# Offsets of a graph attention layer as three bfloat16 parts, and a later wait for a bias

### Which function is being tuned?

```python
h = (x @ W).reshape(N, H, C)
al_s = jnp.einsum('nhc,hc->nh', h, a_src)
al_d = jnp.einsum('nhc,hc->nh', h, a_dst)
e = jax.nn.leaky_relu(al_s[src] + al_d[dst], NEG_SLOPE)
m = jax.ops.segment_max(e, dst, num_segments=N)
ex = jnp.exp(e - m[dst])
denom = jax.ops.segment_sum(ex, dst, num_segments=N)
alpha = ex / (denom[dst] + 1e-16)
msg = h[src] * alpha[:, :, None]
out = jax.ops.segment_sum(msg, dst, num_segments=N)
out = out.reshape(N, H * C) + bias      # then elu
```

### What does the change do?

The offsets are split into three bfloat16 parts (the rounded value, the rounded remainder, the remainder of that), for the first two groups of tiles on POOL and for the last on DVE. The 24 columns are turned as bfloat16 and copied as 24 rows; the selector has 24 rows and ones at the three parts of one offset, so one product adds them up. The selector is now made on POOL in `edge_maxima`, no longer by DVE in the counting. ACT's wait for the bias moves to its first use. The second layer uses `by_diag` and stays as it was.

```diff
         dve.tensor_scalar(key, key, -1.0, 0.5, ALU.mult, ALU.add).then_inc(self.keys_made, 1)
-        dve.tensor_copy(s.sel[:, :, :], s.ident[0:8, 0:8].unsqueeze(2).to_broadcast([8, 8, P]))
...
+        left = sb("left", [P, NT, 8], F32)
+        parts = sb("parts", [P, NT, 3, 8], BF16)
+        fold = sb("fold", [3 * 8, 8], F32)
...
+        PART_BASE = (2, 0, 0)
+
+        def split_rest(eng, g):
+
+            a, b = TILES[g]
+            base = PART_BASE[g]
+            eng.wait_ge(rest_ready, 2 * (g + 1))
+            eng.tensor_copy(parts[:, a:b, 0, :], rest[:, a:b, :]).then_inc(part_step[g], 1)
+            eng.wait_ge(part_step[g], base + 1)
+            eng.tensor_tensor(left[:, a:b, :], rest[:, a:b, :], parts[:, a:b, 0, :], ALU.subtract).then_inc(part_step[g], 1)
+            eng.wait_ge(part_step[g], base + 2)
+            eng.tensor_copy(parts[:, a:b, 1, :], left[:, a:b, :]).then_inc(part_step[g], 1)
+            eng.wait_ge(part_step[g], base + 3)
+            eng.tensor_tensor(parts[:, a:b, 2, :], left[:, a:b, :], parts[:, a:b, 1, :], ALU.subtract
+                              ).then_inc(part_step[g], 1)
...
             if by_diag:
                 spread_rest(dve, 2)
+            else:
+                split_rest(dve, 2)
...
             if by_diag:
                 for g in range(2):
                     spread_rest(pool, g)
+            else:
+                three = [s.ident[0:3 * 8, 8 * i:8 * (i + 1)] for i in range(3)]
+                pool.tensor_tensor(fold[:, :], three[0], three[1], ALU.add).then_inc(part_step[0], 1)
+                pool.wait_ge(part_step[0], 1)
+                pool.tensor_tensor(fold[:, :], fold[:, :], three[2], ALU.add).then_inc(part_step[0], 1)
+                pool.wait_ge(part_step[0], 2)
+                pool.tensor_copy(s.sel[:, :, :], fold[:, :].unsqueeze(2).to_broadcast([3 * 8, 8, P]))
+                for g in range(2):
+                    split_rest(pool, g)
...
-                    pe.wait_ge(rest_ready, 2 * (g + 1))
+                    pe.wait_ge(part_step[g], PART_BASE[g] + 4)
                     pe.wait_ge(row_copied, g + 1)
                     for t in range(a, b):
-                        ins = pe.transpose(s.ps[g][0:8, (t - a) * P:(t - a + 1) * P], rest[:, t, :], s.ident[:, :])
+                        ins = pe.transpose(s.ps[g].bitcast(BF16)[0:3 * 8, (t - a) * P:(t - a + 1) * P],
+                                           parts[:, t, :, :].rearrange("p i j -> p (i j)"), s.ident_bf[:, :])
...
-                    ins = act.activation(offsets[:, columns(g)], s.ps[g][0:8, 0:(b - a) * P], ACT.Copy)
+                    ins = act.activation(offsets[:, columns(g)], s.ps[g].bitcast(BF16)[0:3 * 8, 0:(b - a) * P],
+                                         ACT.Copy)
...
             def elu(n):
                 w = width(n)
                 col = units[n // HCC][0] * HCC + n % HCC
+                if n == 0:
+                    act.wait_ge(b1_loaded, 16)
                 act.wait_ge(scaled, n + 1)
...
-            act.wait_ge(b1_loaded, 16)
             for n in range(weights.steps + weights.ACT_STEPS):
...
-        s.sel = sbuf(nc, scope, "sel", [8, 8, P], F32)
+        s.sel = sbuf(nc, scope, "sel", [3 * 8, 8, P], BF16)
...
-        offsets = sbuf(nc, scope, "offsets", [8, NPAD], F32)
+        offsets = sbuf(nc, scope, "offsets", [3 * 8, NPAD], BF16)
```

More of the change, by code:

```diff
@@ L920, in edge_maxima @@
         rest_ready = sem("rest_ready")
-        rest_diag_made = [sem(f"rest_diag_made{g}") for g in range(3)]
+        left = sb("left", [P, NT, 8], F32)
+        parts = sb("parts", [P, NT, 3, 8], BF16)
+        fold = sb("fold", [3 * 8, 8], F32)
+        part_step = [] if offsets_b is not None else [sem(f"part_step{g}") for g in range(3)]
+        rest_diag_made = [] if offsets_b is None else [sem(f"rest_diag_made{g}") for g in range(3)]
         rest_turned = sem("rest_turned")
```

### What did one profiled run look like?

How to read it: one execution, slowest core, us unless ns; L and a number is a source line. 1 busy time by engine, 2 the same in 40 slices (tenths; PEclk the granted TensorE clock), 3 DMA queues, 4 the chain that set the end, 5 groups by cost and what they waited for, 6 DMA issues and landing times. The chain is left out here.

```text
span 2088.6 us, 32087 instructions
## 1 busy us (share of the span) xinstructions
PE 1743.7 (83%) x11746; PEld 985.5 (47%) x11747; DVE 1309.2 (63%) x2373; ACT 1081.0 (52%) x1887; POOL 649.3 (31%) x733
## 2 busy tenths in 40 slices
PE   4889785999998799779638999999999989528995
PEld 2444343555554466545315545454545435315563
DVE  8778777777774322496337667777767756636424
ACT  4675436777783200264403665666666783235432
POOL 7887102433341100042110333333333441230004
PEclk9999996999999799889769999999999998769998
DMA  4011100011111621030160000000000002388537
GB/s 160 1 41 41 25 14 23 17 33 34 34 33 50 195 80 37 1 113 38 69 232 16 24 8 16 8 16 9 9 1 2 1 6 94 140 319 275 200 118 274
DMA packets 88537, 146.66 MB, mean 70 GB/s; under 512 B 14866, under 2 KB 57106, under 8 KB 88384
## 3 DMA queue, kind: packets, MB, share of 16 engines
q1 hardware_dynamic: 82400, 118.21, 17.0%
q0 software_dynamic: 5984, 26.39, 3.8%
HBM read 91.13 MB, written 53.44 MB: 69 GB/s over the span
## 5 line engine op out<-in xcount | busy, mean ns | idle before, releaser
L1982 POOL TENSOR_TENSOR a_p_lo<-a_work,a_p_hi 128x416 f16<-128x416 f32 (+3 forms) x220 | 216.6, 1009 | 442.9 <-ACT a_p_hi L2048 442.9
L2094 DVE TENSOR_REDUCE a_maxima<-bank 128x1 f32<-128x418 f32 (+3 forms) x360 | 195.7, 584 | 27.0 <-PE bank L2183 24.1
L1170 POOL TENSOR_TENSOR x<-g_work,g_p_hi 128x416 f16<-128x416 f32 (+1 forms) x120 | 122.3, 1039 | 278.5 <-ACT g_p_hi L1164 277.8
L2039 ACT ACTIVATE a_work<-bank 128x416 f32<-128x416 f32 (+2 forms) x360 | 165.8, 513 | 50.0 <-PE bank L2205 49.1
L2048 ACT ACTIVATE a_p_hi<-a_work 128x832 f16<-128x832 f32 (+2 forms) x180 | 161.6, 898 | 5.2
L2183 PE MATMUL bank<-a_k,a_q 128*128 128x418 f16 (+3 forms) x360 | 110.5, 353 | 63.4 <-DVE a_k L2082 36.0
L75 PE MATMUL bank<-g_p_hi,h_hi 128*128 128x416 f16 (+1 forms) x480 | 163.4, 340 | 0.0
L76 PE MATMUL bank<-x,h_hi 128*128 128x416 f16 (+1 forms) x480 | 162.9, 339 | 0.0
L77 PE MATMUL bank<-g_p_hi,h_lo 128*128 128x416 f16 (+1 forms) x480 | 162.8, 339 | 0.0
L258 POOL TENSOR_SCALAR h_hi<-e_iota,e_table 125x128 f16<-125x128 f16 x240 | 154.0, 660 | 15.6 <-PE bank L469 15.5
L2204 PE MATMUL bank<-a_q,a_k 128*128 128x416 f16 (+2 forms) x360 | 124.7, 346 | 8.4 <-DVE a_q L2098 8.4
(11 more groups left out here) (365 smaller groups left out, 4786.3 us busy)
## 6 DMA issues: line engine op xcount, KB each, us to landing
x_w<-in_L_ffn_W SPq DMA_DIRECT2D x48, 384.0 KB, 4.9
slot_rows<-a_stack SPq DMA_DIRECT2D x2, 5184.0 KB, 23.8
x_row<-slot_rows SPq DMA_DIRECT2D x27, 384.0 KB, 4.4
slot_out<-x_y SPq DMA_DIRECT2D x27, 384.0 KB, 2.6
qkv_w<-in_L_ffn_Wqkv SPq DMA_DIRECT2D x18, 384.0 KB, 3.5
p_w<-in_L_gnn_W SPq DMA_DIRECT2D x4, 1536.0 KB, 6.8
w<-in_L_gnn_W SPq DMA_DIRECT2D x16, 384.0 KB, 6.0
p_x_hi<-hidden_hi POOLq DMA_DIRECT2D x4, 1024.0 KB, 7.8
```

The source lines that it names most:

```text
L1170: ins = pool.tensor_tensor(self.lo[:, u % 2, k + i, 0:w], work[:, i, :], self.hi[:, u % 2, k + i, 0:w], ALU.subtract)
L1982: ins = pool.tensor_tensor(p_lo[0:r, n % RING, hd, 0:w], work[0:r, n % RING, hd, 0:w], p_hi[0:r, n % RING, hd, 0:w], ALU.subtract)
L2039: ins = act.activation(work[0:r, n % RING, hd, 0:w], s.ps[2 * (n % 2) + hd][0:r, 0:w], ACT.Exp, scale=scale)
L2094: ins = dve.tensor_reduce(maxima[0:rows(t), hd * NT + t, g:g + 1], bank[0:rows(t), 0:w], AX.X, ALU.max)
```

### How fast was the old version?

| what | value |
|---|---|
| profiled execution: time, span | 2090.64 us, 2088.6 us |
| PE, DVE, ACT, POOL busy | 83%, 63%, 52%, 31% of the span |
| block of maxima (first layer) | from about 311 to 336 us |
| block of aggregation | from about 337 to 672 us |
| spreads of the offsets (L1120) | 48 products recorded, median 509 ns, 336.6 to 597.5 us |
| ACT's wait for the bias (L1132, from DMA) | 7.1 us, once |
| DVE's copy into the selector (L342) | 1.63 us, at 22.22 us |

### What happened to the run time?

The edit saved 1.2% of the run time.

The changed kernel takes 2066.77 us (median of four runs, 2062.96 to 2067.59) where the kernel before takes 2092.74 us beside it (2089.36 to 2094.93). The ratio is 0.9878 with a 95% interval of 0.9857 to 0.9899, so it is faster by 21 to 30 us. (The prediction was counted from an earlier median of the kernel before, 2090.97 us.) The profiled executions differ by 23.0 us in their spans (2088.6 and 2065.6 us).

A forecast was written before the change was run, and what follows sets the result against it. TensorE was taken to set the pace from 365 us to the end of the first layer's aggregation. The terms 12.0 + 5.2 + 1.2 + 0.8 - 0.5 = 18.7 us gave 2072.3 us, range 2066 to 2079 us.

The forecast's parts named there:

- Whatever TensorE's queue sheds comes off the time: From 365 us to the end of the first layer's aggregation, TensorE sets the pace, so work it sheds shortens the time.
- 1.33 us from each of nine spreads, 12.0 us: Aggregation's TensorE-paced stretch: each spread falls from 1.68 us to about 0.35 us; nine of twelve spreads give 12.0 us.
- ACT starts 5.2 us sooner, with the block beginning 0.5 us later for the split: Aggregation's start: ACT begins near 338.1 us, not 343.35 us, after one short spread; DVE's split costs some 0.5 us.
- The third spread gives 1.2 us, because the low clock covers more of what follows: Third spread, 3.14 us at the low clock: it shrinks, but only half the saving, 1.2 us, is counted.
- POOL's splits may hold TensorE for 0.5 us: Maxima stage: POOL's splits, priced by no row, may delay TensorE's turn of the next mask by about 0.5 us.
- DVE's copy gives up to 0.8 us: Early on: DVE's 1.63 us copy of the selector goes away, which may give up to 0.8 us.

### Why was the prediction right in direction and too small?

Forecast were 18.7 us off 2090.97 us, to 2072.3 us. Measured are 26 us by the medians (2092.74 to 2066.77 us), 21 to 30 us by the interval of the ratio, and 23.0 us between the two profiled spans. A spread is here the pair of small products at the head of each of the 12 units of the aggregation; the block of aggregation runs from its first spread to its last product.

**The main cause.** The layer's aggregation takes 318.1 us in place of 335.3 us, 17.2 us less, from two edits that meet in one block. With the three bfloat16 parts alone, the bias wait in its old place, the block lost 11.5 us and the kernel took 2079.20 us (ratio 0.9950). With the moved wait alone it lost 3.5 us and the kernel took 2085.47 us (ratio 0.9982). Kernels with the same block agree in its length within 1.0 us. The last 2.2 us need both: ACT's first step stood behind the bias (6.8 us after the block's first product) and, once that was gone, behind the float32 spread (3.2 us after it); with both gone it starts 0.9 us after it.

**"Whatever TensorE's queue sheds comes off the time": right.** Between 385 and 598 us of the kernel before, TensorE has no idle time, and the unit's period fell from 26.35 to 25.21 us, all of the 1.14 us that a spread lost.

**"1.33 us from each of nine spreads, 12.0 us": too much, 10.3 us.** This is a mis-sized term. The working replaced all that a spread adds by two products at the pace of their neighbours, 0.35 us. But gaps of about 0.1 us stand at both ends of a spread in either form, and in float32 one more inside it. In float32 the four recorded products start 0.35 us apart where they follow at pace (385.74, 386.09, 386.44 us), so that four of them are 1.41 us of the 1.68 us, and the gaps 0.27 us. After, from the last product before a spread to the next sum it is 0.72 us (400.57 to 401.29 us), of which 0.18 us are the neighbour's own, so 0.54 us: 0.35 us for the two products and 0.19 us of gaps. Why the gaps are there is not shown; where the stream goes from the sums of the denominator to those of the aggregate, which changes the operand too, the starts stay 0.18 us apart. The Trainium skill, FP8 and Floating Point Precision, TensorE Precision Notes, says that a true float32 product makes four passes through the array. The trace agrees, with 0.70 us for a float32 product of the spread (two records 0.35 us apart) against 0.18 us for a float16 one, four times.

**"ACT starts 5.2 us sooner, with the block beginning 0.5 us later for the split": right.** Inside the block ACT starts 5.9 us sooner. Ahead of it the split's four operations took 0.21 us each, as estimated, and the bfloat16 transposes gave 0.2 us back (0.63 to 0.42 us up to ACT's copy), so the split costs 0.6 us and 5.2 us are left. In this pair of profiles the maxima block ahead of the split was 0.4 us shorter (24.08 to 23.72 us), and the two together come to 5.6 us.

**"The third spread gives 1.2 us, because the low clock covers more of what follows": 1.1 us, by another mechanism.** The spread shrank by 2.27 us (3.07 to 0.80 us), but 1.14 us were lost again within unit 0 (26.54 us from its first sum to the next spread before, 27.68 us after). The low clock (1.2 GHz) covered no more of what follows: behind the spread nine products are recorded with over 0.5 us in both executions, up to 361.50 us before and 350.70 us after. What took the gain is POOL. TensorE now catches up with POOL's low halves and waits; timeline of the kernel after:

```profile
355.14 0.35 PE L1411 MATMUL bank<-g_p_hi,ones 128*128 128x418 f16 x1 [0.16 <-POOL x L1202]
...
357.80 0.35 PE L1411 MATMUL bank<-g_p_hi,ones 128*128 128x418 f16 x1 [0.72 <-POOL x L1202]
```

and the same step in the changed kernel with DVE's copy put back:

```profile
360.47 0.35 PE L1412 MATMUL bank<-g_p_hi,ones 128*128 128x418 f16 x1 [0.60 <-POOL x L1203]
```

Against the pace of 0.18 us the first two of these starts come 0.32 and 0.88 us late, 1.2 us together, as much as was lost. The second and the third are both 23.88 us after their block's first product (333.92 and 336.59 us), though in the second kernel the clock rose later, after 11 such slow products. So POOL sets this step, not the clock. Before there was no such wait.

**"POOL's splits may hold TensorE for 0.5 us": they did not.** The first group's operations took 0.21 to 0.24 us each, and DVE's maxima kept their rhythm of 1.61 us past them. The timeline of the kernel after shows the transposes right behind the first split, and DVE's next two tiles:

```profile
322.31 0.24 POOL L968 TENSOR_TENSOR m_parts<-m_left,m_parts 128x32 bf16<-128x32 f32 x1
322.61 0.60 PE L1057 MATMUL bank<-ident_bf,m_parts 128*24 128x128 bf16 x4 [0.59 <-POOL m_parts L968]
...
322.87 1.46 DVE L992 CUSTOM_DVE_ANT_0 m_shifted<-x,bank 128x1250 f32<-128x1250 f32 x1
...
324.48 1.46 DVE L992 CUSTOM_DVE_ANT_0 m_shifted<-x,bank 128x1250 f32<-128x1250 f32 x1
```

**"DVE's copy gives up to 0.8 us": neither shown nor refuted.** The first stage, all that stands ahead of the maxima block, ended 2.94 us sooner in the profiled execution. Over eight profiles its end lies at 307.9 us on average without the copy (three, within 4.6 us), at 309.8 us with it (four, within 2.8 us) and at 314.0 us with four of them (one). With the moved wait in both, the kernel without the copy and the one with it have the same ratio, 0.9982. The half of the copy's 1.63 us was taken without a row that said how much of it the stage would hide.

**How much of the nearness is luck.** In the terms of the forecast the profiled pair shows 10.3 + 5.6 + 1.1 us in the aggregation and its start, 2.9 us in the first stage and nothing for POOL's splits, 19.9 us up to the end of the aggregation, and 3.1 us behind it. Only the first three, about 17 us, are shown to be the change's work, and that is less than the 18.7 us forecast. That the sum came out too small, and not too large, is owed to the other 6.0 us, whose cause is not shown, and to what the medians show beyond this pair. With them the time lies 0.8 us inside the lower end of the forecast range, 2066 us.

**What stays open.** Behind the aggregation the changed kernel gained another 3.1 us (19.9 to 23.0 us). In the six other kernels measured, whose work there is the same, this stretch moved by -1.8 to +0.5 us against the kernel before. The 3.1 us are what is left of larger steps both ways: at the start of ACT's same operation (`heads_hi`, 1437.80 us before and 1412.77 us after) the lead had grown by 5.1 us since the end of the aggregation, and it shrank again behind it. One step can be placed. From `heads_hi` at 1223.97 us to ACT's next operation it was 2.16 us before, and 0.71 us after (from 1201.88 us), and the granted clock differs just there. These are the 10 us around that place before and after, by windows (the clock is the third number from the end):

```profile
1220.00:1230.00 10.00, 8.88 (x53) 3.85 (x53) 7.75 (x16) 5.56 (x10) 3.81 (x4) 0.83 0.01 2
1197.90:1207.90 10.00, 8.80 (x67) 4.14 (x67) 8.87 (x18) 6.64 (x12) 3.81 (x4) 1.00 0.01 2
```

All eight profiles divide by this. The step takes 2.16 to 2.17 us, with a granted clock of 0.83 around it, in the kernel before and in those with the copy taken out, with four copies and with all but the parts; it takes 0.71 us, at a clock of 1.00, in the changed kernel and in those with the moved wait alone, the parts alone and the copy put back. So one stretch of low clock that an execution has or has not goes with 1.45 us here. All three kernels with the parts are on the short side, but so is one of the five without them, so whether the change has any part in where such stretches fall is not shown. The medians' 26 us are 3 us more than the profiled executions show, and lie within the interval. The separate gains by the ratios (3.8 us for the wait, 10.5 us for the parts, 2.1 us for the copy) sum to 16.4 us and are each uncertain by 2 to 4 us. The other way round, the ratios leave 21.7 us, uncertain by some 5 us, for the parts on top of the two other edits (0.9982 to 0.9878), where the block gave 13.4 us. So the gain of the block, about 17 us, is firm, and what lies above it in the whole time is open.

### What carries over to other kernels?

Where an engine has no idle time over a stretch, a small product in another format that stands at the head of each unit is paid in full: change it, but price the new one from the last product before it to the first behind it, since the gaps at both ends (0.1 us each here) stay. A wait at the head of an engine's stream for data that is used much later can hide a second gate behind it; ask where the engine would stand with the first one gone, because two edits can be worth more together (17.2 us) than apart (3.5 and 11.5 us). When a unit's start moves forward, look at the engine that feeds it (here POOL): it takes back what it cannot deliver sooner.

### What did the runs show of the hardware that was not expected?

In the kernel that makes DVE's copy (8 x 1024, float32) four times in a row, the four took 1.63, 1.52, 0.74 and 0.68 us. The first two began while POOL was in a subtraction of 128 x 512, and both ended 0.54 us after that subtraction did (23.99 behind 23.45 us, 25.55 behind 25.01 us). Beside the last two it is POOL that was slow: its first two comparisons of 125 x 128 took 1.48 and 1.05 us, the next one 0.60 us, and in the kernel before, with no copy beside them, the first two took 0.62 and 0.59 us. POOL's timeline, first with four copies, then in the kernel before:

```profile
22.21 1.23 POOL L669 TENSOR_TENSOR h_lo<-p_w,h_hi 128x512 f16<-128x512 f32 x1
26.46 1.05 POOL L258 TENSOR_SCALAR h_hi<-e_iota,e_table 125x128 f16<-125x128 f16 x1
27.49 0.60 POOL L258 TENSOR_SCALAR h_hi<-e_iota,e_table 125x128 f16<-125x128 f16 x1
```

```profile
24.85 0.62 POOL L258 TENSOR_SCALAR h_hi<-e_iota,e_table 125x128 f16<-125x128 f16 x1
25.46 0.59 POOL L258 TENSOR_SCALAR h_hi<-e_iota,e_table 125x128 f16<-125x128 f16 x1
```

The Trainium skill, SBUF — State Buffer, Who interferes with whom, says that DVE and GpSimd share a pair of ports, which a copy in a two-port mode takes for the whole instruction, so that one of the two waits for the other. The trace agrees in this, and both ways: first DVE is held up, then POOL. That the mode was such a one is not shown here.

The first stage ended at 308.15 to 310.99 us in four kernels whose instructions are the same up to there, and the granted clock of this stage was not the same from one execution to the next (between 120 and 160 us it was 0.91 in the kernel before and 0.96 in the changed one). A single pair of profiles could not have priced a 1.6 us edit there.
